# Four-head key spreading, routing marks in PSUM, and a new order of TensorE's work in a four-block kernel

## The edit

The change touches every stage. The diff is cut to its core; plain renamings (`psL[:, h]`, `marks[:]`), the new semaphores and buffers, and the loads of attention are left out.

```diff
 window attention
-        KBD = [sb(f"kbd{s}", [128, 2, NW, 8, W], F32) for s in range(2)]
+        KBD = [sb(f"kbd{s}", [128, 2, NW, 4, W], F32) for s in range(2)]
-        psT = ps("psT", [128, 2, G])
-        psS = [ps(f"psS{s}", [128, H, W]) for s in range(2)]
+        psS = [ps(f"psS{s}", [128, 2, 512]) for s in range(2)]
-        KEYS = [(), (), (0, 5), (5, 8)]
+        KEYS = [(), (), (0, 2), (2, 4)]
+            nc.gpsimd.tensor_tensor(quarter_mask[:], head_mask[:, 0:4], head_mask[:, 4:8], ALU.add).then_inc(pool_seq, 1)
             def split_hi(g):
-                nc.scalar.activation(xhi[:], psT[:], ACT.Copy).then_inc(hi_ready, 1)
+                for k in range(2):
+                    act.wait_ge(xT_done, 2 * g + k + 1)
+                    nc.scalar.activation(xhi[:, k, :], psQ[k][:], ACT.Copy).then_inc(hi_ready, 1)
 # ScalarE spreads keys(0, 1), (1, 2), (2, 3), (3, 4) where it did (0, 2), (2, 4), (4, 6), (6, 8)
             def split_lo(g):
-                nc.vector.tensor_tensor(xlo[:], psT[:], xhi[:].bitcast(F32), ALU.subtract).then_inc(lo_ready, 1)
+                for k in range(2):
+                    dve.wait_ge(hi_ready, 2 * g + k + 1)
+                    nc.vector.tensor_tensor(xlo[:, k, :], psQ[k][:], xhi[:, k, :].bitcast(F32), ALU.subtract).then_inc(lo_ready, 1)
             def transposes(g, s):
+                for k in range(2):
+                    if not (isinstance(g, int) and g == 0):
+                        pe.wait_ge(proj_taken, 8 * g - 1 + k)
+                    for t in range(4):
+                        last = nc.tensor.transpose(psQ[k][:, 128 * t:128 * t + 128], XN[s][:, t, 128 * k:128 * k + 128], T.ident[:])
+                    last.then_inc(xT_done, 1)
             def scores(g, s, t):
                 for c in range(2):
                     for w in range(4):
-                        last = nc.tensor.matmul(psS[t % 2][32 * w:32 * w + 32, 8 * c:8 * c + 8, :], QT[s][:, c, tok],
-                                                KBD[s][:, c, 4 * t + w, :, :], start=True, stop=True)
+                        for r in range(2):
+                            rows = slice(64 * r, 64 * r + 64)
+                            last = nc.tensor.matmul(psS[t % 2][32 * w:32 * w + 32, r, 128 * c:128 * c + 128], QT[s][rows, c, tok],
+                                                    KBD[s][rows, c, 4 * t + w, :, :], start=True, stop=True)
 routing
+        marks = psLogits[:, G // 4:G // 4 + TI * E].rearrange("p (t e) -> p t e", e=E)
+        rank_here = psLogits[:, G // 4 + TI * E:G // 4 + TI * E + E]
             def add_attention(q):
-                for t in range(TI):
-                    nc.vector.tensor_tensor(XO[q % 3][:, t, :].rearrange("p (c d) -> p c d", d=16), X[q % XB][:, t, :].rearrange("p (c d) -> p c d", d=16),
-                                            A[q % 2][:, :, t, :], ALU.add).then_inc(xo_ready, 1)
+                nc.vector.tensor_tensor(by_slice(XO[q % 3][:]), by_slice(X[q % XB][:]), A[q % 2][:].rearrange("p c t d -> p t c d"),
+                                        ALU.add).then_inc(xo_ready, 1)
             def choose(g, ahead):
+                seq.did(nc.vector.tensor_copy(rank_here, rank[:]))
 experts
-            for g in range(2):
-                fetch_slots(g, g)
+                if q < 2:
+                    fetch_slots(q, q)    # between the clears of XG
 # the last group's outputs are added, and scattered, tile by tile; the first two of four tiles after first_half_done
 projection
 # x is loaded before the weights; w_hi is made by ScalarE, w_lo after the first normalise; the first transposes don't wait for the weights
 attention
-        LEAD = 6
-        OUT_AT, MAX_AT, VALUES_AT, NORM_AT = 9, 13, 4, 5
+        LEAD = 5
+        OUT_AT, MAX_AT, VALUES_AT, NORM_AT = 7, 13, 4, 3
 # X and Y: eight buffers each, not four; the keys' and values' first two loads are issued by ScalarE; queries, keys and values on semaphores of their own
 # at the end VectorE makes oT_lo from PSUM and adds x to the scaled output in one operation; before, ScalarE and GpSimd did it in four
-                key(0), query(0, 0), key(1), last_values(6)
-                key(2), query(1, 2), key(3), last_values(7)
-                query(2, 3), key(4), key(5), query(3, 5), key(6), query(4, 6), key(7)
+                key(0), key(1), last_values(6)
+                query(0, 1), key(2), query(1, 2), key(3), last_values(7)
+                key(4), query(2, 4), key(5)
                 if not first(pp):
                     turn_values(pp - 1)
-                query(5, 7), key(8), output(), query(6, 8), query(7, 8), key(9), key(10), values(pp, pb % 4, 0)
-                key(11), query(8, 11), key(12), query(9, 12), turns(), values(pp, pb % 4, 1)
-                query(10, 12), key(13), key(14), values(pp, pb % 4, 2)
-                query(11, 14), key(15), query(12, 15), key(16), values(pp, pb % 4, 3)
-                key(17), query(13, 17), key(18), values(pp, pb % 4, 4)
-                key(19), query(14, 19), key(20), query(15, 20), values(pp, pb % 4, 5)
+                query(3, 5), key(6), output(), query(4, 6), query(5, 6), key(7), key(8), values(pp, pb % 4, 0)
+                key(9), query(6, 9), key(10), key(11), query(7, 11), query(8, 11), key(12), turns(), values(pp, pb % 4, 1)
+                query(9, 12), key(13), key(14), values(pp, pb % 4, 2)
+                query(10, 14), key(15), query(11, 15), key(16), values(pp, pb % 4, 3)
+                query(12, 16), key(17), key(18), values(pp, pb % 4, 4)
+                key(19), query(13, 19), query(14, 19), key(20), values(pp, pb % 4, 5)
+                query(15, 20)
```

More of the change, by code:

```diff
@@ L313, in spread_keys @@
                     last = nc.scalar.activation(KBD[s][:, 0, :, h, :], KT[:, 0, :].rearrange("p (w k) -> p w k", w=NW), ACT.Copy,
-                                                scale=head_mask[:, h:h + 1])
-                if heads[1] == 8:
+                                                scale=quarter_mask[:, h:h + 1])
+                if heads[1] == 4:
                     last.then_inc(first_keys_ready, 1)
@@ L350, in group @@
                         takes(1)
-                        keys(0, 2)
+                        keys(0, 1)
                         takes(2)
@@ L354, in group @@
                         takes(3)
-                        keys(4, 6)
+                        keys(2, 3)
                         takes(4)
@@ L363, in group @@
                     if t == 1:
-                        keys(2, 4)
+                        keys(1, 2)
                     if t == 2:
-                        keys(6, 8)
+                        keys(3, 4)
             groups(act, NG, group)
@@ L410, in spread_keys @@
                 for h in range(*heads):
-                    last = nc.vector.tensor_scalar(KBD[s][:, 1, :, h, :], KT[:, 1, :].rearrange("p (w k) -> p w k", w=NW), head_mask[:, h:h + 1], None, ALU.mult)
-                if heads[1] == 8:
+                    last = nc.vector.tensor_scalar(KBD[s][:, 1, :, h, :], KT[:, 1, :].rearrange("p (w k) -> p w k", w=NW), quarter_mask[:, h:h + 1], None, ALU.mult)
+                if heads[1] == 4:
                     last.then_inc(keys_ready, 1)
@@ L417, in softmax @@
                 after(dve, pc_ready, n - 1)
-                nc.vector.reduce_max(mx[:], psS[b][:], AX_X).then_inc(mx_ready, 1)
+                by_half = psS[b][:, :, 0:H // 2 * W].rearrange("p r (h k) -> p r h k", k=W)
+                maxima = mx[:].rearrange("p (r h) -> p r h", r=2)
+                nc.vector.reduce_max(maxima, by_half, AX_X).then_inc(mx_ready, 1)
                 dve.wait_ge(mx_ready, n + 1)
-                nc.vector.tensor_tensor(PR[b][:], psS[b][:], mx[:].unsqueeze(2).broadcast_to([128, H, W]), ALU.subtract).then_inc(s_shifted, 1)
+                nc.vector.tensor_tensor(PR[b][:].rearrange("p (r h) k -> p r h k", r=2), by_half,
+                                        maxima.unsqueeze(3).broadcast_to([128, 2, H // 2, W]), ALU.subtract).then_inc(s_shifted, 1)
             def weights_by_key(n, b):
@@ L471, in transposes @@
                 pe.wait_ge(xn_ready, g + 1)
[L472 to L476, removed]
+                for k in range(2):
[4 more added lines that the diff above has]
+                    last.then_inc(xT_done, 1)
             def project(g, part):
                 if part == 0:
-                    pe.wait_ge(lo_ready, g + 1)
+                    pe.wait_ge(lo_ready, 2 * g + 2)
                 after(pe, proj_taken, 8 * g + part - 1)
@@ L1054, in _ @@
             all_groups(pool, group)
-            scatter(NG - 1, 1, (NG - 1) % 4)
+            for t in range(TI):
+                pool.wait_ge(last_y_ready, t + 1)
+                T.settle(pool)
+                nc.gpsimd.indirect_dma_start(x, bass.IndirectOffsetOnAxis(ap=index[(NG - 1) % 4][:, t:t + 1], axis=0), Y[1][:, t, :], None,
```

(109 more changed lines are left out.)

68 lines of the change are left out of this document (37 added, 31 removed).

## What the kernel has to compute

```python
x = x + window_attention(layernorm(x), w_qkv_a, b_qkv_a)   # 16 heads of 16, windows of 32 keys
x = x + experts(layernorm(x), Wg, w1, w2)                  # top 1 of 16, capacity 1024, 256 -> 1024 -> 256, relu
x = x + attention(layernorm(x), w_qkv_b, w_o)              # 16 heads of 16, softmax over 1024 keys
x = x + experts(layernorm(x), Wg, w1, w2)

# experts: idx = argmax(softmax(x @ Wg)); a token's place in its expert is the count of
# earlier tokens with the same idx; tokens past the capacity give 0
# combined = expert_out[idx, place] * gate * (place < C)
```

## Where the time went without the edit

| | before |
|---|---|
| median of 3, us | 6009.92 |
| profiled execution, its own time, us | 6003.23 |
| span of its profile, us | 6001.4 |
| mean granted TensorE clock | 0.967 |
| TensorE busy, us | 5491.4 (92%) |
| TensorE weight loads, us | 3697.5 (62%) |
| VectorE busy, us | 4566.3 (76%) |
| ScalarE busy, us | 3573.0 (60%) |
| GpSimd busy, us | 1569.2 (26%) |

### Profiler output for the unedited kernel

The page is one execution under the profiler, slowest core; times in us unless marked ns, Lnnn a source line. Parts: engine busy times, 40 slices in busy tenths (PEclk is TensorE's granted clock), DMA queues, the critical chain, the costliest instruction groups (busy, mean ns, idle before and its releaser), DMA issues. The chain is left out here.

```text
span 6001.4 us, 127338 instructions
## 1 busy us (share of the span) xinstructions
PE 5491.4 (92%) x47968; PEld 3697.5 (62%) x47968; DVE 4566.3 (76%) x7538; ACT 3573.0 (60%) x5381; POOL 1569.2 (26%) x2095
## 2 busy tenths in 40 slices
PE   7888846999989979999999999999999996799998
PEld 5666635999977834444444444444444444599998
DVE  6888867555546768888888888888888885756554
ACT  5666633333324547777777777777777776433332
POOL 4666634333320000111111111111111113533332
PEclk9999968999999979999999999999999998899999
DMA  1111194222218921111111111111111112222221
GB/s 49 42 49 49 39 255 123 85 87 84 98 50 295 334 97 44 56 55 57 57 55 56 55 57 58 55 56 55 57 58 55 56 53 89 80 86 87 86 93 52
DMA packets 315519, 495.75 MB, mean 83 GB/s; under 512 B 36314, under 2 KB 221028, under 8 KB 311024
## 3 DMA queue, kind: packets, MB, share of 16 engines
q1 hardware_dynamic: 290544, 425.73, 22.7%
q0 software_dynamic: 24576, 64.56, 3.3%
HBM read 321.82 MB, written 168.82 MB: 82 GB/s over the span
## 5 line engine op out<-in xcount | busy, mean ns | idle before, releaser
L1707 DVE TENSOR_REDUCE at_best<-at_psM 128x2 f32<-128x1024 f32 x2048 | 2409.8, 1219 | 349.3 <-PE at_psM L1751 349.1
L1663 ACT ACTIVATE at_p<-at_psE 128x1024 f32<-128x1024 f32 (+1 forms) x2688 | 2067.9, 819 | 597.5 <-PE at_psE L1767 561.0
L1767 PE MATMUL at_psE<-at_q,at_k 50*128 50x512 f32 x4096 | 1128.4, 428 | 84.8 <-ACT at_p L1663 83.3
L1751 PE MATMUL at_psM<-at_k,at_q 48*128 48x512 f32 x4096 | 1100.1, 455 | 47.5 <-DMA at_v<-scratch_v 26.4
L1777 PE MATMUL at_psO<-at_p,at_v 128*17 128x256 f32 x16384 | 1089.3, 384 | 0.0
L1767 PEld LDWEIGHTS at_psE<-at_q,at_k 50*128 50x128 f32 x4096 | 559.3, 186 | 493.7 <-ACT at_p L1663 246.8
L1088 ACT ACTIVATE e_h_hi<-e_psH 128x512 fp32r<-128x512 f32 x512 | 306.5, 599 | 919.7 <-PE e_psH L90 771.6
L1162 DVE SCALAR_TENSOR_TENSOR e_h_lo<-e_psH,e_h_hi 128x512 fp32r<-128x512 f32 x512 | 353.8, 691 | 601.6 <-ACT e_h_hi L1088 532.5
L1777 PEld LDWEIGHTS at_psO<-at_p,at_v 128*17 128x17 f32 x16384 | 378.0, 97 | 560.5 <-issue 329.3
L1751 PEld LDWEIGHTS at_psM<-at_k,at_q 48*128 48x128 f32 x4096 | 495.1, 187 | 361.0 <-DVE at_best L1707 171.5
L90 PE MATMUL e_psE<-e_w_hi,e_h_hi 128*128 128x256 f32 x2048 | 582.8, 285 | 0.0
(11 more groups left out here) (202 smaller groups left out, 8548.2 us busy)
## 6 DMA issues: line engine op xcount, KB each, us to landing
e_w_raw<-in_w SPq DMA_DIRECT2D x64, 1024.0 KB
scratch_qk<-cp_qkh SPq DMA_DIRECT2D x64, 512.0 KB
scratch_qk<-cp_qkl SPq DMA_DIRECT2D x64, 512.0 KB
at_q<-scratch_qk SPq DMA_DIRECT2D x256, 128.0 KB
at_k<-scratch_qk SPq DMA_DIRECT2D x256, 128.0 KB
scratch_v<-cp_va SPq DMA_DIRECT2D x32, 544.0 KB
at_v<-scratch_v SPq DMA_DIRECT2D x128, 136.0 KB
a_x<-in_x SPq DMA_DIRECT2D x32, 512.0 KB
```

Source lines behind the costliest of these rows:

```text
L1663: nc.scalar.activation(P[:, u:u + n, :], src, ACT.Exp, scale=HD ** -0.5).then_inc(p_ready, 1)
L1707: nc.vector.reduce_max(best[j % 2][:, h, :, qt], psM[h][:], AX_X).then_inc(m_taken, 1)
L1751: last = nc.tensor.matmul(psM[h][:, a, :], Q[j][r, 128 * qt:128 * qt + 128], K[j][r, 512 * h:512 * h + 512], start=True, stop=True)
L1767: last = nc.tensor.matmul(psE[:, u - u0 if n == 2 else 2, :], K[j][r, 128 * kc:128 * kc + 128], Q[j][r, 512 * half:512 * half + 512], star ...
```

## Timing with the edit

Change in run time: -2.5%.

The changed kernel takes 5861.16 us (median of four, 5853.73 to 5866.23) where the kernel before, in the same comparison, takes 6009.86 us: ratio 0.975, 95% interval 0.9733 to 0.9767, 148.7 us less. The profiled executions differ by a little less, 6001.4 and 5864.5 us of span, 136.9 us.

A forecast was written before the change was run, and what follows sets the result against it. Window attention was taken as bound by VectorE and TensorE, both busy, and attention by TensorE, for which the others wait. Terms 50 + 40 + 20 + 5 = 115 us, so 6010 - 115 = 5895 us, range 5820 to 5960.

The forecast's parts named there:

- The two large terms: Window attention, 50 us, and attention, 40 us, of the 115 us forecast.
- Window attention, forecast 50 us: Window attention: fewer key spreads and a shorter VectorE wait, limited by TensorE, over 32 groups: 50 us.
- TensorE would let 1.6 us a group through: Window attention: VectorE would give 3.6 us a group, but equally busy TensorE lets through perhaps 1.6 us.
- counted nothing for the score matmuls: Window attention: twice as many score matmuls of half the columns; row halves may overlap, nothing counted for it.
- The prediction's other count: Window attention: splitting transposed tokens by halves shortens VectorE's 2.8 us wait for the high part by about 1 us.
- Attention, forecast 40 us: Attention: nothing removed, only reordered; a third to a half of about 93 us over 128 pairs, 40 us.
- TensorE's idle time, 81 us in 2500: Attention: TensorE's idle time, about 93 us over 128 pairs, is what a smoother order could recover.
- value products that start earlier: Attention: the reordering starts value products two key groups earlier, within the 40 us term.
- The prediction's rival: Attention: new order starves VectorE's maxima or ScalarE's exponentials, 1 us in each of 128 pairs, 6063 us; slower 0.07.
- Edges, forecast 20 us: Attention's shorter tail and split first loads, the projection's start, expert stages' ends and starts: together about 20 us.
- one wrong sign: Beginning of attention: split loads counted as a gain within the edges' about 20 us, no size of their own.
- Routing, forecast 5 us: Routing: seven instruction starts fewer in each of 16 additions of attention, against one small copy more, about 5 us.

## Looking back

### Why the prediction was right, and where it was not

The measured time, 5861.2 us, lies in the range of 5820 to 5960 and 34 us under the forecast of 5895. The two large terms came from where they were forecast, but the reasoning inside both missed a step, and that both came out near their size is in part luck. Of the 115 us forecast, the profiled executions show 136.9: about 5 more in window attention, 10 more in the pairs of attention, 8 more in routing. The medians differ by 148.7; in which stage the other 12 lie is not shown.

Main cause. Two stages give 111 of the 137 us by which the profiled spans differ: window attention 54.8 us, attention 56.0 us. In window attention three costs went together: four of eight spreading operations on VectorE and on ScalarE, 0.38 us of TensorE in each of 128 tiles, and a shorter wait between the high and low parts. With all three put back the stage takes 769.3 us, for 767.4 before and 712.6 after. In attention it is the order of TensorE's work: with TensorE's old sequence put back, and with it the lead of the maxima and the places of output and normalisation, the kernel takes 5906.7 us, and the period of a pair is 22.07 us for 21.71.

Window attention, forecast 50 us, measured 54.8. The prediction took the spreads and about 1 us of the wait, and then guessed that TensorE would let 1.6 us a group through. The step that failed is the one that counted nothing for the score matmuls: split into row halves of 64 rows and 128 columns, a tile's scores take 0.60 us for 0.98. TensorE, 89% busy before and after, passes a group in 20.8 us for 22.4 (550 us over 26.5 and 24.5 groups), and its busy time of a group fell from 20.0 to 18.5 us, by what the scores of four tiles became shorter. With the scores back at 0.98 us the stage saves 38.4 us: that much, 1.2 us a group, was in what the prediction counted, so its 1.6 us were guessed too high and the missing term made up for it. The other engines were not free either: with only the spreads doubled the stage saves 40.0, with only the halves joined 44.7. Each cost put back alone shows 14.8, 16.4 and 10.1 us, 41.3 in sum, and together they show 56.7. No engine is the bottleneck by itself: the engines hand a tile round, each in a fixed order, so a cost on one is partly hidden in its waits for the others. With only the spreads doubled VectorE has 2.8 us more work a group, but a group takes 0.5 us longer, as VectorE's wait for the outputs that TensorE transposes falls from 63.1 to 5.8 us in 550. The prediction's other count, 1 us a group off VectorE's waits, missed as well: the wait for the high parts fell by 1.8 us, but the one for the transposed outputs, 2.4 us, was new, and VectorE's idle time of a group rose from 3.2 to 3.8 us.

The Trainium skill, in "TensorEngine Tiling (Array Packing)", section "Key Properties", says that different tiles of the array load and multiply in parallel. The fall from 0.98 to 0.60 us for the same products agrees with that. But no run shows that the two row halves ran at the same time: with all matmuls of one half ahead of the other's, which was meant to keep them apart, a tile still took 0.62 us. Why is open.

Attention, forecast 40 us, measured 50 in the pairs and 6 more around them. Two steps of the reasoning failed. First, the gain was to come out of TensorE's idle time, 81 us in 2500. Of the 0.39 us that a pair became shorter, 0.15 was idle time, 19 us over 128 pairs, and 0.25 was busy time, 32 us, with the same matmuls. So the profile's busy time held time that another order can win; in which matmuls it lay no row here settles. Second, the prediction put it down to value products that start earlier. With the old order and only these moved up, a pair takes 23.92 us, 1.85 more, because they then wait for VectorE's read-out of the pair before and hold up ScalarE's scores for 2.42 us. In the changed kernel they do not wait: it also lets VectorE normalise behind the fourth maximum and not the sixth, and asks for fewer maxima before that. The prediction's rival, a new order that starves an engine and costs 1 us a pair, did not come about with the whole order; with half of the move it did. The shorter lead of the maxima is worth nothing: with six steps again the pair takes 21.71 us. How much each of the moved pieces gives was not told apart.

Edges, forecast 20 us, measured about the same, with one wrong sign in it. The two expert stages give 5.2 and 5.1 us, the projection 2.8. From the end of the last exponentials of attention to the first load of the next stage it took 25.1 us and takes 15.1. But the split loads at the beginning of attention did not help: from the first load to the first matmul it took 16.4 us and takes 19.7. No run put one of these edits back alone.

Routing, forecast 5 us for fewer starts of additions, measured 3.7 and 9.3; this term was too small. In the first stage the additions did fall, from 44.2 to 36.6 us of VectorE, 16 operations for 128. What that stage saved is uncertain: it took 242.1 us in the one trace of the kernel before, and 238.4 after, the longest of ten kernels that all have the same code there; the other nine took 227.5 to 235.0. The second stage has no such additions. Its saving has a mechanism that the prediction did not count. These are VectorE's lines of the second routing stage before:

```profile
L814 DVE TENSOR_TENSOR r_onehot<-r_marks,r_best 128x128 bf16<-128x128 f32 x16 | 19.2, 1202 | 0.1
L805 DVE SCALAR_TENSOR_TENSOR r_marks<-r_below,r_rank 128x128 f32<-128x128 f32 x16 | 18.0, 1127 | 0.1
...
L818 DVE TENSOR_TENSOR r_pairs<-r_onehot 128x64 bf16<-128x64 bf16 x16 | 2.8, 174 | 0.1
L821 DVE TENSOR_TENSOR r_quads<-r_pairs 128x32 bf16<-128x32 bf16 x16 | 2.5, 158 | 0.1
```

and after:

```profile
L833 DVE TENSOR_TENSOR r_pairs<-r_onehot 128x64 bf16<-128x64 bf16 x16 | 14.9, 934 | 0.1
...
L836 DVE TENSOR_TENSOR r_quads<-r_pairs 128x32 bf16<-128x32 bf16 x16 | 9.1, 571 | 0.1
...
L820 DVE SCALAR_TENSOR_TENSOR r_psLogits<-r_below,r_psLogits 128x128 f32<-128x128 f32 x16 | 4.5, 282 | 0.1
...
L829 DVE TENSOR_TENSOR r_onehot<-r_psLogits,r_best 128x128 bf16<-128x128 f32 x16 | 4.5, 278 | 0.1
```

With the marks in PSUM two operations fall from 1127 and 1202 ns to 282 and 278; but the next two, on half and a quarter of the elements, rise from 174 and 158 ns to 934 and 571. The means mix short and long ones. In both timelines the long ones begin while GpSimd makes the table entries, in two operations of 3.8 us together, and end within 0.2 us of the end of one of them, as here after:

```profile
4969.31 3.80 POOL L731 TENSOR_TENSOR r_entry<-r_onehot,r_what 128x1024 f32<-128x1024 bf16 x2
...
4971.90 1.25 DVE L833 TENSOR_TENSOR r_pairs<-r_onehot 128x64 bf16<-128x64 bf16 x1
```

In the first group of this stage, beside which GpSimd makes no entries, the same addition takes 0.17 us:

```profile
4936.93 0.17 DVE L833 TENSOR_TENSOR r_pairs<-r_onehot 128x64 bf16<-128x64 bf16 x1
```

With the new copy of 170 ns the five save 0.43 us a group, 6.8 us in 16 groups, of the 9.3. The Trainium skill, in "SBUF — State Buffer", section "SBUF: two separate sides", says that VectorE and GpSimd share a pair of ports as an exclusive lock, which a VectorE operation takes against a reading GpSimd operation when two of its inputs lie in SBUF. By that rule the marks leave the lock and the additions of pairs meet it; the rows agree, but no run took GpSimd's work away from the later groups.

### What to carry to other kernels

Where several engines hand a tile round in fixed orders, a cost put back alone can understate its share, as here: put back all of them together as well, and compare the stage, not the kernel. A busy share near 97% is no limit on what an order can win: with the same matmuls, busy time itself fell by 0.25 us a pair. A wait that shrinks can come back in front of another operation, so compare an engine's whole idle time. When value products are moved up, move what frees their accumulator too: one without the other cost 1.85 us a pair.

### What the runs showed of the hardware

Sixteen float32 matmul records of 128 rows and 256 columns took 0.98 us, 32 of 64 rows and 128 columns for the same products 0.60, with the halves alternating, and 0.62 with one after the other. VectorE's additions of 128 x 64 bf16 elements took 174 ns in one kernel and 934 in the other on average, with the same operands in the same memory: 0.17 us where GpSimd made no table entries, 1.25 us where they began in the midst of them.
